# Products of probabilities with context, projections and pair adds one step of the loop sooner

**Profiler page.** One profiled execution on the slowest core, in us unless ns is written; L12 is line 12 of the kernel. 1 busy time (PEld: TensorE's weight loads), 2 busy tenths in 40 slices (PEclk: granted clock), 3 DMA queues, 4 the chain that ended last, 5 costly groups with the idle time before them and its releaser, 6 DMA issues.

```text
span 479.7 us, 7708 instructions
## 1 busy us (share of the span) xinstructions
PE 431.9 (90%) x2828; PEld 248.4 (52%) x2828; DVE 354.7 (74%) x677; ACT 280.7 (59%) x377; POOL 75.0 (16%) x61
## 2 busy tenths in 40 slices
PE   7997998497989999989999599999987899999992
PEld 4696653143545554445554255545864555555551
DVE  4599558979899879888999678798695455444434
ACT  4553647967968759868679568766432333233340
POOL 6155000023060060140410500000310100000000
PEclk9999999888999999999999999999998999999996
DMA  8941002999999999999999989989999999993201
GB/s 242 371 128 31 1 1 41 199 203 198 217 201 188 173 200 211 203 208 189 200 190 184 191 161 184 170 164 196 243 262 224 257 237 244 240 219 69 45 1 38
DMA packets 234765, 83.03 MB, mean 173 GB/s; under 512 B 194472, under 2 KB 234216, under 8 KB 234472
## 3 DMA queue, kind: packets, MB, share of 16 engines
q1 hardware_dynamic: 234490, 82.31, 84.6%
q10 hardware_dynamic: 238, 0.23, 0.1%
HBM read 33.83 MB, written 0.46 MB: 71 GB/s over the span
## 4 chain that ended last, share of the span: by engine, by line
PE 52%; DVE 21%; SPq 10%; DMA 7%; issue 4%; POOL 3%; ACT 2%; DVEq 0%; POOLq 0%; ACTq 0%
PE ps L785 9%; DVE ra L1459 7%; DVE ra L1434 6%; PE ps L965 4%; PE ps L1007 4%; PE ps L1033 4%; DMA ra<-ra 4%; SPq L394 4%; PE ps L729 4%; SPq L388 3%; PE ps L1018 3%; PE ps L747 3%; PE ps L749 3%; PE ps L748 3%; PE ps L797 2%
## 5 line engine op out<-in xcount | busy, mean ns | idle before, releaser
L1459 DVE SCALAR_TENSOR_TENSOR ra<-ra,rr 128x1500 f16<-128x1500 f32 x56 | 104.1, 1859 | 13.4 <-DMA ra<-ra 10.8
L785 PE MATMUL ps<-ra,c 128*128 128x448 f16 x504 | 106.2, 360 | 1.9 <-DMA ra<-ra 1.9
L1155 ACT ACTIVATE ra<-ra,nm 128x1500 f32<-128x1500 f32 x56 | 86.5, 1545 | 31.9 <-DVE nm L1434 31.8
L1434 DVE CUSTOM_DVE_ANT_0 ra<-ps,rb 128x1500 f32<-128x1500 f32 x56 | 96.3, 1720 | 10.0 <-PE ps L749 8.5
L1164 ACT ACTIVATE ra<-ra,rr 128x1500 f16<-128x1500 f32 x56 | 86.0, 1535 | 19.7 <-issue 16.5
L785 PEld LDWEIGHTS ps<-ra,c 128*128 128x128 f16 x504 | 49.4, 100 | 48.1 <-issue 6.3
L747 PE MATMUL ps<-rb,rc 128*128 128x500 f16 x168 | 63.9, 381 | 8.7 <-ACT rb L1135 6.7
L748 PE MATMUL ps<-rb,rc 128*128 128x500 f16 x168 | 63.7, 379 | 0.0
L749 PE MATMUL ps<-rb,rc 128*128 128x500 f16 x168 | 63.5, 378 | 0.0
L1247 ACT ACTIVATE rb<-ps 128x96 f32<-128x96 f32 x32 | 8.0, 251 | 55.3 <-PE ps L1007 55.3
L494 POOL CAST c<-rb 128x1536 f16<-128x1536 f32 x8 | 12.4, 1546 | 175.0 <-DMA rb<-in_ctx 175.0
(11 more groups left out here) (203 smaller groups left out, 601.5 us busy)
## 6 DMA issues: line engine op xcount, KB each, us to landing
ra<-in_L_ffn_w_gate SPq DMA_DIRECT2D x6, 768.0 KB, 5.1
ra<-in_L_ffn_w_up SPq DMA_DIRECT2D x6, 768.0 KB, 8.2
ra<-in_L_ffn_w_down SPq DMA_DIRECT2D x6, 768.0 KB, 10.0
rb<-in_ctx SPq DMA_DIRECT2D x16, 256.0 KB
ra<-in_L_xattn_Wq SPq DMA_DIRECT2D x1, 2048.0 KB, 11.5
ra<-in_L_xattn_Wo SPq DMA_DIRECT2D x1, 2048.0 KB, 17.8
ra<-ra SPq DMA_TRANSPOSE x124, 4.2
rb<-in_ctx SPq DMA_DIRECT2D x8, 192.0 KB
```

The costliest lines, as they stand in the source:

```text
L785: last = nc.tensor.matmul(o, c16[:, (g // 2) % 3, ch, t, :], PT[:, ph, t, cols], start=(t == 0 and ch == 0 and ph == 0), stop=(t == KT - 1 ...
L1155: nc.scalar.activation(sc[:, n % 3, :], sc[:, n % 3, :], ACT.Exp, bias=nm[:, n % 3:n % 3 + 1], scale=-1.0, accum_out=rs[:, n % 3:n % 3 + 1 ...
L1434: nc.vector.tensor_tensor_reduce(out=sc[:, n % 3, :].rearrange("p (k s) -> p k s", s=KB), in0=ps[:, NB * (n % 2):NB * (n % 2 + 1), 0:KB], ...
L1459: nc.vector.scalar_tensor_tensor(PL[:, m % 2, 0:SK], sc[:, m % 3, :], rr[:, m % 3:m % 3 + 1], PH[:, m % 2, 0:SK], ALU.mult, ALU.subtract). ...
```

**Timings so far.**

| what | value |
|---|---|
| median of three runs (lowest to highest) | 481.13 us (478.11 to 481.5) |
| the profiled execution: time, span | 481.39 us, 479.7 us |
| TensorE matmul busy in the span | 431.9 us (90%) |
| VectorE, ScalarE, GpSimd busy | 354.7, 280.7, 75.0 us |
| packets of the DMA queue with loads and transposes | 84.6% of 16 engines' span |
| TensorE, 9 score products of a step, in the chain | 9 x 0.21 us |
| TensorE, 12 and 9 products of a job (L785), in the chain | 2.27 and 1.70 us |
| TensorE, 12 products of a projection (L797), in the chain | 1.31 us |
| 95 to 400 us: TensorE at L713 waited for the context's low half | 6.8 us, 3 times |
| 95 to 400 us: TensorE at L747 waited for cT's copy (L1135) | 6.7 us, 3 times |
| 95 to 400 us: VectorE at L1459 waited for a transpose | 10.8 us, 8 times |

**Reference program.**

```python
q = (text_hidden @ Wq).reshape(B, T_text, 16, 128).transpose(0, 2, 1, 3)
k = (vision_tokens @ Wk).reshape(B, T_vis, 8, 128).transpose(0, 2, 1, 3)
v = (vision_tokens @ Wv).reshape(B, T_vis, 8, 128).transpose(0, 2, 1, 3)
k = jnp.repeat(k, 2, axis=1)
v = jnp.repeat(v, 2, axis=1)
scores = jnp.einsum('bhtd,bhsd->bhts', q, k) / scale
scores = jnp.where(mask, scores, -jnp.inf)
attn = jnp.nan_to_num(jax.nn.softmax(scores, axis=-1), nan=0.0)
out = jnp.einsum('bhts,bhsd->bhtd', attn, v)
out = out.transpose(0, 2, 1, 3).reshape(B, T_text, 16 * 128)
return out @ Wo
x = _layernorm(x + xattn(x, ctx))
```

**Change tried.** Every job starts at step 7b+7 and 7b+10 instead of 7b+8 and 7b+11. The projections and the adds of a pair of batches go one step earlier with it. For odd contexts the second part of the transposes goes from step 3 and bank 7 to step 5 and bank 6, and the waits that guard the banks are fitted to it. Work that came behind the loop (the last blocks of job 13, and high_oT and low_oT of that job) now falls into step 55.

```diff
--- before.py
+++ after.py
@@ -117,7 +117,7 @@
 
 def job_at_step(n):
 
-    b, j = divmod(n - 8, QT)
+    b, j = divmod(n - 7, QT)
     g, k = (2 * b, j) if j < 3 else (2 * b + 1, j - 3)
     step = 4 if j < 3 else 3
     if not 0 <= g < JOBS:
@@ -128,7 +128,7 @@
 def context_at_step(n):
 
     c, j = n // QT + 1, n % QT
-    at = {4: (0, 6), 5: (1, 6), 6: (2, 6)} if c % 2 == 0 else {2: (0, 7), 3: (1, 7), 6: (2, 6)}
+    at = {4: (0, 6), 5: (1, 6), 6: (2, 6)} if c % 2 == 0 else {2: (0, 7), 5: (1, 6), 6: (2, 6)}
     return (c, *at[j]) if c < B and j in at else None
 
 
@@ -755,7 +755,7 @@
                     pe.wait_ge(ctx_split, c + 1)
                     if c >= 2:
                         pe.wait_ge(oT_low, 2 * (c - 2) + 1 if bank == 6 else 2 * (c - 3) + 2)
-                elif u == 2 and c % 2:
+                elif u == 1 and c % 2:
                     if c >= 3:
                         pe.wait_ge(pair_sum, c - 2)
                 else:
@@ -773,7 +773,7 @@
                     if g % 2 == 0 and g // 2 + 1 < B:
                         pe.wait_ge(cT_copied, NB * (g // 2 + 1))
                     if g % 4 == 3 and g // 2 + 2 < B:
-                        pe.wait_ge(cT_copied, NB * (g // 2 + 1) + 2)
+                        pe.wait_ge(cT_copied, NB * (g // 2 + 1) + 1)
                     if g >= 4 and g % 4 < 2:
                         pe.wait_ge(pair_sum, 2 * (g // 4 - 1) + g % 4 + 1)
                     for p in range(2):
@@ -811,10 +811,10 @@
                 if job_at_step(n):
                     weigh(*job_at_step(n))
                 i, j = divmod(n - 2 * QT, 2 * QT)
-                if i >= 0 and j in (4, 5):
-                    project(i, 0, range(4 * (j - 4), 4 * (j - 3)))
-                if i >= 0 and j in (8, 9):
-                    project(i, 1, range(4 * (j - 8), 4 * (j - 7)))
+                if i >= 0 and j in (3, 4):
+                    project(i, 0, range(4 * (j - 3), 4 * (j - 2)))
+                if i >= 0 and j in (7, 8):
+                    project(i, 1, range(4 * (j - 7), 4 * (j - 6)))
 
             y_acc = ps[:, 5:7]
 
@@ -875,7 +875,6 @@
                                                     sel16[:, k, :], start=(k == 0), stop=(k == j))
                 return last
 
-            weigh(*job_at_step(TILES))
             weigh_part(0)
             pe.wait_ge(masked, TILES)
             stay_warm(2, 4)
@@ -1203,7 +1202,6 @@
 
                 nc.scalar.activation(warm[:, k:k + 1], ident[:, 0:1], function)
 
-            high_oT(JOINT - 1)
             high_half(TILES - 1)
             high_part(0)
             std(2, BEFORE)
@@ -1483,14 +1481,13 @@
                 if job_end(n) is not None:
                     low_oT(job_end(n))
                 i, j = divmod(n - 2 * QT, 2 * QT)
-                if i >= 0 and j in (5, 9):
-                    add_pair(i, (j - 5) // 4)
+                if i >= 0 and j in (4, 8):
+                    add_pair(i, (j - 4) // 4)
                 if n >= 2:
                     low_half_of_p(n - 2)
             normaliser(TILES - 1)
             dve.wait_ge(pair_sum, 2 * (NT - 1))
             norm_variance(x_sb, BEFORE)
-            low_oT(JOINT - 1)
             low_half_of_p(TILES - 2)
             low_half_of_p(TILES - 1)
```

**Outcome.** New time over old: 1.0121, so slower.

The changed kernel took 486.28 us (median of 12 runs, 482.39 to 489.18) beside 480.56 us (12 runs, 477.99 to 481.5) for the kernel before: ratio 1.0121, 95% interval 1.0093 to 1.0149. It is slower by 1.2%, or 5.7 us.

A forecast was written before the change was run, and what follows sets the result against it. The prediction took the loop to be bound almost wholly by TensorE, with unchanged work per batch. From 481.1 us it added 2 for stalls at job starts and took off 1 for the ends: 482 us, range 476 to 489.

The forecast's parts named there:

- The term that was too small: Stalls at job starts on low-half transposes still in flight: 0 to 1 us each, about 0.2 us mean over 15 starts, +3 us.
- one tile, number 31: Its low half's transpose, issued at 226.40, lands near 230.6; a job started at 229.40 would stall about 1.2 us.
- a chain of waits in the loop: Long attention loop: the chain runs almost wholly through TensorE, whose work per batch stays the same after the change.
- waits that TensorE has anyhow: In the loop, part of the +3 us falls into existing waits for context (6.8 us in three), leaving +2 us.
- The tail: Behind the loop: 1.70 us of products leave, but the chain through tile 53's low half and transpose means no gain there.
- The strongest way to a faster time: Starts don't stall and TensorE limits the whole loop, saving an early heavy step and 1.7 us: 476 us; over 1% faster 0.17.

**Why the prediction named the right mechanism and too small a loss.**

The forecast was 482 us, no change within 1% as the likeliest case; the kernel took 486.28 us, inside the range of 476 to 489 us but slower by 1.2%.

**Main cause.** Each probability is split into a high half and a low half, and both are transposed by DMA before TensorE multiplies them with the context (the products of a job). With one step less between a tile and its use, TensorE reaches a job's first products before the transpose of the low half of the job's last tile has landed. Its waits there grew from 1.9 us (once) to 12.0 us (ten times) in the profiled executions. The proof is a reordering: with the high halves' products first in a job's first step and the low halves' last, those waits shrank to 3.5 us and the kernel took 480.86 us, level with the kernel before (ratio 1.0013, 0.9981 to 1.0045) and 5.4 us below the changed kernel at the same granted clock; the same reordering in the kernel before did nothing (481.36 us, ratio 1.0011, 0.9973 to 1.0049).

**The term that was too small.** The forecast named this wait, but put it at 0.2 us in the mean over 15 starts, 3 us in all. It measured 12.0 us, four times that, over 14 starts: the products of 14 jobs run in the loop (504 of them, 36 for each), and both halves of the last batch come behind it. The estimate rested on one tile, number 31, whose transpose was issued 0.6 us after its low half was ready. The 1.2 us of stall worked out from it didn't come at that job at all, and the mean of 0.2 us had no row behind it. Tile 31 was also the mildest case of those that share their steps with a load of the next context. At tile 24 of the changed kernel the low half was ready at 193.11 and its transpose issued at 195.42, 2.3 us later. SyncE spent 5.4 us there from one low half's transpose to the next (190.00 to 195.42), while VectorE, not held up, went on every 3.7 us (from 189.41 to 193.14). The kernel before had shown it: at the same tile the distance was 2.0 us, and VectorE waited 10.8 us for transposes in 8 waits, which the forecast didn't use as a sign that the queue was behind. The Trainium skill, "DMA: Bandwidth & Descriptors", section "Anatomy of one DMA — SWDGE (gpsimd) path", says, of DMAs as such, that the wait on a semaphore happens on the issuing sequencer before dispatch; by that rule a transpose stands behind everything its issuer has still to wait for and issue. The trace agrees, with 2.3 us of delay for that tile, all of it spent on the issues ahead of it.

**The path that was wrong.** The forecast began with a chain of waits in the loop that runs almost wholly through TensorE. In the kernel before, TensorE's five largest lines had 37% of that chain from 80 to 330 us, VectorE's two 22% and SyncE's three (issues of transposes and loads) 18%. The queue that the earlier starts then ran into was on the path already.

**The step that was missing.** Nothing was said of ScalarE. The end of a batch's second job moved into the step in which ScalarE also copies the last part of the transposed context, cT. The reading of the job's result (high_oT) stands first there, so the next batch's scores wait for the copy (12.7 us in seven waits, six of them of 1.5 to 1.6 us, beside 6.7 us in three before). To remove this wait alone gave nothing: with the copy put first, the kernel took 487.51 us, since the starts' waits grew from 12.0 to 19.4 us. The two waits lie one behind the other on the same path, and the transposes come last. Only with the reordering of the products as well did the copy's order count: 476.94 us, 3.9 us less, and faster than the kernel before (ratio 0.9895, 0.9857 to 0.9932; part of that may be the clock, 0.983 against 0.976 in the mean).

**What held.** The forecast said that part of the loss would fall into waits that TensorE has anyhow, and it did, though the forecast put this at 1 us: 6.8 us for the context and 3.4 us for low_oT, VectorE's part of a job's result, went away. The waits for transposes and for the copy grew by 10.1 and 6.0 us, the smaller ones by 2.7 us; that leaves 8.6 us, and the loop was 8.7 us longer. The tail gave almost nothing, as forecast: from the mask of tile 55 to the end of the span it was 152.1 us instead of 153.4, though 1.7 us of products had left it, because its path goes through tile 53's low half and transpose. The 2.4 us that the profiled execution gained ahead of the loop went with a higher granted clock there and are no part of the change.

**The strongest way to a faster time** supposed that the starts would not stall. They did, in ten of 14. With the low halves due last and the copy first the kernel reached 476.94 us. That this is near the 476 us named for that case is no proof of it: the starts still waited 6.8 us in nine waits there.

**What stays open.** How much of the 12.0 us is due to the late queue and how much to the short lag isn't settled by a time. The trace parts the waits by their starts. The four at first jobs of a batch, 7.5 us, are those whose transpose was issued 1.9 to 4.1 us after the low half. The six at second jobs, 4.5 us, had it issued within 0.25 us; there the lag was too short even with a prompt issue. By the order of the rows, VectorE's work for some of those tiles was also held up while GpSimd prepared the next context (one operation took 2.42 us instead of 0.16), but no run took that away. Moving a batch's loads behind the first job's last tile cut the waits of the first jobs to 2.5 us and raised those of the second to 8.8 us, with no gain in time (489.52 us, ratio 1.0182), but it moved GpSimd's work as well. In the kernel before, issuing the loads from GpSimd cut VectorE's waits for transposes from 10.8 to 4.4 us and took 477.69 us (ratio 0.9936, 0.9897 to 0.9975), with TensorE's waits nearly unchanged (23.2 us against 23.4) and the clock a little higher (0.979 against 0.974 in the mean). The same edit in the changed kernel took 505.57 us at a granted clock of 0.95 to 0.957, which I can't explain. Transposes were left on one queue in all runs; the Trainium skill, "DMA: Bandwidth & Descriptors", section "Silent corruption: two transposing streams in flight at once", says that two queues that transpose at the same time can spoil each other's results. No run here shows that.

**What to carry to other kernels.**

Before a consumer is moved closer to its producer, measure the slack at each of its starts, from the end of the producer's work through the issue on the queue to the landing, and in the steps where the queue is fullest, not at one convenient tile. A wait of an engine that has time to spare (here VectorE for transposes) can be the sign of a queue that is behind, and that queue is the next limit. If the deadline is missed by a microsecond, order the consumer's work so that what comes last is used last; and when two waits lie one behind the other, test both edits together, since one alone can show nothing.

**What the runs showed of the hardware.**

A DMA transpose of a 128 x 1536 fp16 tile kept SyncE busy for 1.5 us (low halves) and 1.8 us (high halves) in the median of the changed kernel. The low halves landed 4.0 us after their issue, against 4.2 us in the kernel before. Where two transposes and a load were issued in one step, the issues took longer than VectorE's work of the step (5.4 against 3.7 us, around 190 us of the changed kernel). VectorE's operation on 128 x 1 numbers, 0.16 us by itself, took up to 2.97 us where GpSimd was at work on the next context, and ended within 0.02 us of it.
